# Wide attention: the transposes of a step's first four heads wait for GpSimd's first normalising operation and all exponentials only

**Trace summary.** One profiled execution on the slowest core, in us unless ns is written; L12 is line 12 of the kernel. 1 busy time (PEld: TensorE's weight loads), 2 busy tenths in 40 slices (PEclk: granted clock), 3 DMA queues, 4 the chain that ended last, 5 costly groups with the idle time before them and its releaser, 6 DMA issues. The chain is left out here.

```text
span 1829.5 us, 46859 instructions
## 1 busy us (share of the span) xinstructions
PE 1712.9 (94%) x17896; PEld 1094.6 (60%) x17896; DVE 1096.6 (60%) x2372; ACT 872.4 (48%) x2183; POOL 640.2 (35%) x1075
## 2 busy tenths in 40 slices
PE   4999989899999999878978999979999989999898
PEld 2555554577777777656665444446777765555454
DVE  5677767566666666553176777762222336777676
ACT  3555526456555555535344444434433336454354
POOL 4466508233232322302011455500000004666673
PEclk9999989999999999999998999979999999999999
DMA  5000041000000000010000000000000010000000
GB/s 115 2 3 3 2 118 35 9 7 8 5 8 7 5 8 4 2 47 23 23 28 24 3 3 3 3 1 0 1 0 0 0 35 13 2 3 2 2 24 23
DMA packets 47823, 27.66 MB, mean 15 GB/s; under 512 B 11024, under 2 KB 44560, under 8 KB 47632
## 3 DMA queue, kind: packets, MB, share of 16 engines
q1 hardware_dynamic: 42896, 24.64, 4.9%
q10 hardware_dynamic: 4736, 0.35, 0.2%
HBM read 22.88 MB, written 2.10 MB: 14 GB/s over the span
## 5 line engine op out<-in xcount | busy, mean ns | idle before, releaser
L837 DVE TENSOR_REDUCE neg_max<-scores 128x8 f32<-128x1024 f32 x192 | 235.0, 1224 | 131.9 <-PE scores L579 45.9
L1911 POOL TENSOR_TENSOR probs<-probs,inverse 128x512 f32<-128x512 f32 x128 | 133.3, 1041 | 322.8 <-DVE inverse L2115 322.8
L547 PE MATMUL scores<-k_diag,q_all 32*128 32x512 f32 x768 | 217.0, 642 | 6.5 <-ACT k_all L706 4.4
L561 PE MATMUL turned<-q_diag,k_all 32*128 32x512 f32 x768 | 216.4, 637 | 0.5 <-ACT probs L748 0.5
L748 ACT ACTIVATE probs<-turned 128x1024 bf16<-128x1024 f32 (+1 forms) x128 | 131.2, 1025 | 172.5 <-PE turned L593 172.5
L432 POOL TENSOR_TENSOR k_diag<-k_all,hmask 128x512 f32<-128x512 f32 x96 | 100.0, 1043 | 323.2 <-ACT k_all L706 293.9
L2049 ACT ACTIVATE probs<-scores,neg_max 128x128 f32<-128x128 f32 x512 | 180.8, 387 | 5.3 <-DVE neg_max L2107 5.3
L1569 ACT ACTIVATE hidden_f<-hb_f,b_f 128x512 f32<-128x512 f32 x128 | 88.1, 688 | 129.7 <-PE hb_f L1515 129.5
L1524 PEld LDWEIGHTS yb_f<-w_f,hidden_f 128*128 128x128 f32 x1024 | 119.2, 192 | 14.8 <-issue 14.8
L2040 ACT ACTIVATE heads_t<-heads 128x512 f32<-128x512 f32 x64 | 38.3, 598 | 173.3 <-PE heads L1976 173.3
L1524 PE MATMUL yb_f<-w_f,hidden_f 128*128 128x128 f32 x1024 | 119.3, 275 | 0.0
(11 more groups left out here) (326 smaller groups left out, 3744.2 us busy)
## 6 DMA issues: line engine op xcount, KB each, us to landing
ctx_t<-in_ctx_t_dram SPq DMA_DIRECT2D x24, 256.0 KB, 3.3
w_f<-in_L_ffn_W_dram SPq DMA_DIRECT2D x16, 256.0 KB, 3.2
x_state<-in_x_dram SPq DMA_DIRECT2D x4, 512.0 KB, 8.0
ctx_t<-in_ctx_t_dram SPq DMA_DIRECT2D x16, 128.0 KB, 2.1
out_dram<-x_state SPq DMA_DIRECT2D x7, 256.0 KB, 2.3
w_f<-in_L_ffn_We_dram SPq DMA_DIRECT2D x1, 1024.0 KB, 6.4
taps_f<-in_L_ffn_conv_w_dram SPq DMA_DIRECT2D x1, 768.0 KB, 6.3
y_weights_or_value_parts<-_ffn_expert_weights_dram SPq DMA_DIRECT2D x1, 512.0 KB, 4.4
```

The costliest lines, as they stand in the source:

```text
L547: last = nc.tensor.matmul(scores[pair][:, (g % 2) * 512:(g % 2 + 1) * 512], cols(q_all, b, S)[quad_rows(g), :], k_diag[quad_rows(g), b % 2 ...
L561: nc.tensor.matmul(turned[:, (g % 2) * 512:(g % 2 + 1) * 512], cols(k_all, b, S)[quad_rows(g), :], q_diag[quad_rows(g), b % 2, :, :].rearr ...
L837: v.tensor_reduce(neg_max[:, b % 2, 8 * pair:8 * pair + 8], scores[pair][:, :].rearrange("p (h k) -> p h k", k=S), axis=X_AXIS, op=ALU.max ...
L1911: nc.gpsimd.tensor_tensor(p4, p4, inverse[:, n % 2, CH * h:CH * h + CH].unsqueeze(2).to_broadcast([P, CH, S]), ALU.mult).then_inc(s["prob_ ...
```

**Timings so far.**

- median of 3 runs: 1828.62 us (1827.49 to 1828.67)
- the profiled execution, its own time: 1831.42 us
- its span in the trace: 1829.5 us
- mean granted TensorE clock: 0.979
- transposes L2000, first to last start: 348.8 to 783.5 us
- TensorE busy in 600 to 640 us: 39.30 of 40.00 us
- GpSimd busy in 600 to 640 us: 12.49 of 40.00 us
- granted clock in 440 to 780 us: 1.00

**Computes.**

```python
def _L1_xattn_ref(q, k, v, w_q, w_k, w_v, w_o):
    qh = (q @ w_q.T).reshape(b, n, H, D_K).transpose(0, 2, 1, 3)
    kh = (k @ w_k.T).reshape(b, n, H, D_K).transpose(0, 2, 1, 3)
    vh = (v @ w_v.T).reshape(b, n, H, D_V).transpose(0, 2, 1, 3)
    scores = jnp.einsum('bhid,bhjd->bhij', qh, kh) / math.sqrt(D_K)
    scores = jnp.where(causal[None, None], scores, -jnp.inf)
    attn = jax.nn.softmax(scores, axis=-1)
    out = jnp.einsum('bhij,bhjd->bhid', attn, vh)
    out = out.transpose(0, 2, 1, 3).reshape(b, n, H * D_V)
    return out @ w_o.T
...
x = x + jnp.tanh(g_xattn[1]) * _L1_xattn_ref(_layernorm(x, axis=-1), ctx_1024, ctx_1024, ...)
```

**Change tried.** TensorE's transposes of a step no longer start with a wait for both of GpSimd's operations. They start with a wait for both groups of exponentials, then each half of the transposes waits for the GpSimd operation on its own four heads.

```diff
@@ -1992,8 +1992,9 @@
             def turn(n):
                 if not real(n):
                     return
-                pe.wait_ge(s["prob_done"], 2 * n + 2)
+                pe.wait_ge(s["exp_done"], 2 * n + 2)
                 for h in range(2):
+                    pe.wait_ge(s["prob_done"], 2 * n + h + 1)
                     for c in range(CH):
                         for r in range(2):
                             at = r * 512 + (CH * h + c) * DKW
```

**Predicted.** The prediction took TensorE as this stage's bottleneck. 33 waiting steps times 0.33 us saved 10.9 us, less 1 to 4 us for added waits, net about 8 us: 1820.5 us, range 1816.5 to 1827.

**Effect.** About level: a run takes 0.49% less time than it did.

The changed kernel takes 1820.54 us (median of 6 runs, 1819.97 to 1821.00) beside 1828.05 us for the kernel before in the same comparison (6 runs, 1826.80 to 1830.38). The ratio is 0.9951, 95% interval 0.9940 to 0.9962: faster, by 7.5 us of medians.

A forecast was written before the change was run, and what follows sets the result against it.

The forecast's parts named there:

- the idle time in front of the transposes: TensorE's 37.9 us of idling, 67 times, for GpSimd's normalising; time saved there was to stay in the loop.
- The number of waiting steps: Steps whose transposes on TensorE wait for GpSimd's second operation: about 33 of 64.
- The gain per waiting step: First eight transposes run ahead of GpSimd's second operation: 0.33 us saved per waiting step, 10.9 us in all.
- The cost of the added waits: Two more semaphore waits per step on TensorE: 0.02 to 0.06 us per step, or 1 to 4 us.
- The strongest case on the other side: Middle wait drains transposes, delays weight loads: 0.25 us in each of 64 steps, 16 us, 1834 us; slower 0.09.

**Why the prediction came true, and which of its terms were off.**

**The main cause.** The kernel became 7.5 us faster (1828.05 to 1820.54 us) because TensorE, which is the bottleneck of this stage, had stood idle for GpSimd's second normalising operation of a step in two steps of every four and in each of the last four, and now does the first eight of the step's 16 transposes in that wait. Each step that waits is 0.25 us shorter: from GpSimd's end to the start of the contexts it was 0.70 us and is 0.45 us. The steps that do not wait are unchanged, 1.58 to 1.59 us from scores to contexts. Four steps take 27.22 instead of 27.72 us.

**What shows it.** With one more GpSimd operation in every step, so that all 64 waited, the same change gained 14.35 us (1862.80 to 1848.45 us), close to twice as much. With GpSimd's second operation shortened from 1.04 to 0.61 us, the kernel before gained 13.2 us by itself, and the timelines then left only 2.9 us to the change, in steps that still waited.

**That the idle time in front of the transposes is on the path** was right. It was read from three things together: TensorE busy 39.30 of 40 us, the idle rows, and a start of the transposes 0.06 us after GpSimd's end in the waiting steps. Shortening an operation of GpSimd, an engine busy 12.49 us of 40, brought TensorE to 240.00 of 240 us.

**The number of waiting steps**, forecast as about 33 of 64 from 67 idle times, which count matmuls and weight loads separately, was right within one: 30 in the full steps and the last four.

**The gain per waiting step** was mis-sized: 0.33 us forecast, as half of a block of 0.66 us, and 0.25 us measured. A block of transposes behind a wait has a part that does not shrink with their number. In the last steps, where the halves stand apart in the trace, the second eight start at 761.63 us and the contexts at 762.02, 0.39 us; the 16 of the kernel before took 0.65 us (769.67 to 770.32). From 0.39 us for eight and 0.64 us for 16 (0.65 in that row) follow, as an estimate, 0.03 us per transpose and about 0.14 us for the block, which is paid behind the wait either way. Timeline rows, first of the changed kernel, then of the one before:

```profile
760.53 1.04 POOL L1911 TENSOR_TENSOR probs<-probs,inverse 128x512 f32<-128x512 f32 x1 [0.35 <-DVE inverse L2116]
...
761.63 0.46 PE L2001 MATMUL scores<-ident,probs 64*128 64x64 f32 x8 [0.84 <-POOL probs L1911]
...
762.02 1.09 PE L1976 MATMUL heads<-probs_t,v_sb 128*64 128x128 f32 x16
```

```profile
769.67 0.72 PE L2000 MATMUL scores<-ident,probs 64*128 64x64 f32 x16 [1.54 <-POOL probs L1911]
...
770.32 1.09 PE L1976 MATMUL heads<-probs_t,v_sb 128*64 128x128 f32 x16
```

The duration that the row gives for a matmul (0.72 us) includes a modelled end; what counts for such a sum is the distance to the next block's start. The Trainium skill says of the matmul's end, on the page Perfetto Trace Analysis, section Per-instruction lifecycle, that it is estimated; these rows agree, since the next block starts 0.07 us before it.

**The cost of the added waits** was mis-sized too, in the other direction: 1 to 4 us forecast for two waits per step, and nothing measured in the changed kernel. One of the two rides on the ninth transpose; the kernel before with just such a wait, already satisfied, took 1827.59 us beside 1827.73. The other became an instruction of its own, but in the full steps it is done 0.7 us or more before the transposes start. Where it has to wait for the second operation instead, with no transpose moved ahead, the kernel was 4.1 us slower (1831.25 beside 1827.14 us). So the two misses, 0.08 us times 33 or 2.6 us too much and 1 to 4 us for waits that cost nothing, roughly cancelled; that the median came out at the forecast 1820.5 us is luck.

**The strongest case on the other side**, a middle wait that drains the short transposes in every step at 0.25 us each, does not occur: the kernel with just that wait takes the same time as the one without (ratio 1.0000, 0.9991 to 1.0009).

**What the step sum leaves over.** 33 steps of 0.25 us and 0.65 us in step 63, whose transposes ran at a lower clock in the kernel before, make 8.9 us. The profiled runs have the same 8.9 us from the stage's first scores to the contexts behind its last transposes. Then 1.9 us of it went back: from those contexts to the stage's last addition it was 6.8 us before and is 8.7 us now, with a granted clock of 0.50, the lower of the two levels (1.2 GHz of 2.4), from 776 to 784 us, where the kernel before had 0.82 and 1.00 in its last six microseconds. TensorE had been busy 2.31 of the 5 us ahead of it. This is not shown to be a price of the change. In the profiled run of the kernel with only the wait in the middle, which is as fast as the kernel before, the same stretch took 9.5 us. With the shortened operation it took 9.5 us with the change and without it, and with the additional operation 8.2 us with the change and 8.6 us without it. How long it is in the timed runs is not known; their gain of 7.5 us lies between 8.9 and 7.0 us.

**What to carry to other kernels.**

When the bottleneck engine waits for the second of two operations of another engine, splitting its own block at that boundary is worth the time of the part that moves into the wait, once per step that waits, and nothing elsewhere. Count the waiting steps, and take the part's size from the distance between block starts, less what the block pays once. A wait in the middle of a block of short matmuls was free where it was already satisfied. If two waits stand together, see which of them becomes a separate instruction: with the blocking one there, the transposes started 0.08 us later behind GpSimd's end and the kernel was 4.1 us slower.

**What the runs showed of the hardware that was not expected.**

A blocking wait carried by a transpose lets it start 0.05 to 0.06 us after GpSimd's recorded end, one on a separate instruction of TensorE 0.14 us after it: that instruction starts 0.04 us after GpSimd's end, takes 0.05 us, and the first weight load starts 0.03 us behind it. The Trainium skill, page Advanced Engine Details and Errata, section Network/Comms, puts the sequencer's reading of a semaphore at 50 to 100 ns; the difference of 0.08 us lies in that span, but no run here shows that it is this reading.

GpSimd's multiplication of 128x256 took 0.61 us where 128x512 took 1.04 us, so half of the columns saved 0.43 us and not 0.52.
